# A ternary feed-forward kernel: the last tile's split and store, the first loads held, another chain for the first total, and another order of the gate's sums

## The chip, the cores and the metric

The kernel runs on the 8 cores of one Trainium2 chip, each on an eighth of the 8192 tokens; the cores exchange nothing. The time is the device time of the slowest core, in microseconds. Lower is better.

## The reference

For each token row u of 2048 numbers:

```
y = ((u @ W_b_rank @ W_b_state) through 8 butterfly factors) @ W_c_rank @ W_c_model + D_vec * u
x = layernorm(u + y)
scale(W) = mean(|W|) + 1e-8;   Q(W) = clip(round(W / scale), -1, 1) * scale
h = silu(x @ Q(W_up).T) * (x @ Q(W_gate).T)          # 8192 hidden numbers
out = layernorm(x + h @ Q(W_down).T)
```

The scale of a matrix is one number over all of its 16.8 million elements, so nothing of it can be quantised before all of it has been read and summed. Each core reads all three matrices (201 MB) twice, once for the sum and once for the products; the last eight chunks read of W_up stay in place and are read once.

## The kernel before, in words

A core holds 1024 tokens, 8 tiles of 128. Each matrix is cut in 64 chunks of 128 x 2048 float32 (1.05 MB). There is no scheduler: five programs, one per engine, are written out by hand and wait on semaphores.

Stage 1 (0 to about 242 us). SyncE loads the chunks of W_up into eight buffers `slot0` to `slot7`, with the eight tiles of u between them. ScalarE and VectorE each sum the absolute values of their share of the chunks into columns of `acc_u`. TensorE meanwhile does the small first block, and the layernormed rows land feature-major in `s_fm`. The last chunk but one is halved between the two engines; the last comes in four quarter loads with semaphores `d_l[0]` to `d_l[3]`, ScalarE summing quarters 0 and 2 and VectorE quarters 1 and 3. One product with a matrix of ones adds over the partitions, VectorE adds the 68 columns, and three small operations make the thresholds `hc`.

Stage 2 (245 to about 1130). Chunk by chunk VectorE makes the ternary tile `tern[n % 3]` in two passes (L685 and L688), TensorE multiplies it with all tokens (32 products of 128x512, PSUM buffer `ps[n % 4]`), and ScalarE applies silu. Chunks 0 to 63 are W_up, 64 to 127 W_gate. From chunk 8 on SyncE brings the chunks into three buffers `stq`, each load after the quantising of the chunk three before. For the first three it waits only for the end of stage 1's TensorE work. Beside this ScalarE reads W_gate a first time for its sum, `chunk_sum(j)`, with up to four loads under way in `sts0`, `sts1`, `slot15` and `slot14` (`gate_buf`). ScalarE issues each of these loads itself, in the program's order. Its program places two sums after each of the first seven silus, and one after most others. The two `slot` buffers also hold the rows for the last sum of the kernel, which GpSimd stores away (`z_scr`), and later the end of `hid`. VectorE adds the 64 columns after quantising chunk 63, and TensorE makes the total (`total(1)`) ahead of the products of chunk 63.

Stage 3 (to 1574): W_down in four blocks of 16 chunks. In the last block the final four chunks are looped inside the tiles, so that one tile of tokens after the other becomes complete, one every 16 products.

The tail. For each complete tile t VectorE evicts it (`evict_block(3, t)`), takes statistics, adds epsilon; ScalarE takes the root; VectorE makes the reciprocal and `nmr`. The tile's four pieces of 512 columns are normalised: for tiles 0 to 5 ScalarE does three and VectorE one (piece 0, in the wait for the next tile's root). For tiles 6 and 7 each does two, VectorE at once. SyncE stores each tile; the last in two halves of 1024 columns. SyncE waits for all nine stores.

## Time and profile before

| | us |
|---|---|
| median of 3 runs | 1583.97 |
| lowest and highest of them | 1582.93 and 1585.15 |
| the profiled execution | 1586.83 |
| its span, on core 4 (slowest of eight) | 1585.3 |
| spans of the cores | 1582.6 to 1585.3 |
| TensorE busy (share of the span) | 1410.8 (89%) |
| VectorE busy | 947.0 (60%) |
| ScalarE busy | 484.3 (31%) |
| moved by the DMA engines | 428.12 MB, mean 270 GB/s |

Each line of the profile's groups gives the line of the kernel, the engine, the operation, its tiles and count, then its busy time, the mean of one, and the idle time of the engine just before. In a timeline the first number is the start in us from the span's start, the second how long the row lasts; several instructions alike are one row (x16), and the bracket holds the idle time before it and what ended it. ACT is ScalarE, DVE VectorE, PE TensorE, POOL GpSimd, SP SyncE, and a q behind a name is its queue. The granted clock 1.00 is 2.4 GHz and 0.50 is 1.2 GHz.

### The profile page before, as it was taken

The page shows a single profiled execution, that of the slowest core. Times are in us where ns is not written, and L with a number is a line of the kernel's source. Part 1 is how long each engine was busy: PE and PEld are TensorE (multiplying, and loading weights), DVE is VectorE, ACT ScalarE, POOL GpSimd, SP SyncE. Part 2 cuts the span into 40 slices and gives each one's busy share as a digit, 9 for nine tenths or more (in the row PEclk, how much of TensorE's full clock was granted, in tenths as well). Part 3 has the DMA queues.
Part 4 walks back from the last instruction along what each step waited for, and adds up shares of the span by engine and source line. Part 5 has one row for each costly group of instructions (what it writes and reads, how often), then busy time and mean ns, then how long its engine had stood idle before and what let it go on. Part 6 is the DMA issues. An engine that isn't in the chain of part 4 may idle for free.

```text
span 1585.3 us, 17181 instructions; the slowest of 8 cores (1582.6 to 1585.3 us)
## 1 busy us (share of the span) xinstructions
PE 1410.8 (89%) x6600; PEld 656.2 (41%) x6600; DVE 947.0 (60%) x725; ACT 484.3 (31%) x527; POOL 48.9 (3%) x47
## 2 busy tenths in 40 slices
PE   7333208999999999999999999999999999999997
PEld 3222103444444444444444444444444444444443
DVE  3755536555555455556776677667655755756675
ACT  2655433644444434423333333331011010000104
POOL 1222100000000000000000000000000000000000
PEclk9666558999999999999999999999999999999998
DMA  9999999999999999669999999995556644444645
GB/s 293 337 336 334 333 331 301 335 324 325 326 320 325 326 329 306 209 193 328 327 327 327 326 327 329 320 315 195 185 183 196 192 173 153 143 155 159 202 143 213
DMA packets 62738, 428.12 MB, mean 270 GB/s; under 512 B 6577, under 2 KB 6833, under 8 KB 11969
## 3 DMA queue, kind: packets, MB, share of 16 engines
q1 hardware_dynamic: 42464, 283.13, 54.1%
q10 hardware_dynamic: 19042, 135.51, 26.1%
q0 software_dynamic: 1152, 8.39, 1.3%
q8 instruction: 53, 0.87, 0.2%
q14 instruction: 27, 0.22, 0.0%
HBM read 410.23 MB, written 16.78 MB: 269 GB/s over the span
## 4 chain that ended last, share of the span: by engine, by line
PE 86%; DMA 10%; DVE 1%; issue 1%; ACT 1%; SPq 0%; ACTq 0%; DVEq 0%
PE ps L418 56%; PE ps L427 28%; DMA slot<-w_up 6%; DMA slot<-u 3%; PE ps_u L358 1%; DMA dv_s<-d_vec 1%; ACT slot L469 1%; PE ps_u L299 0%; PE ps_f L329 0%; PE ps_r L369 0%; DVE bnst L637 0%; DVE acc_u L620 0%; DVE slot L633 0%; PE ps_s L343 0%; PE ps_y L382 0%
## 5 line engine op out<-in xcount | busy, mean ns | idle before, releaser
L418 PE MATMUL ps<-s_fm,tern 128*128 128x512 bf16 x4096 | 886.3, 380 | 1.9 <-DVE tern L688 1.9
L418 PEld LDWEIGHTS ps<-s_fm,tern 128*128 128x128 bf16 x4096 | 401.2, 98 | 486.1 <-issue 4.6
L685 DVE TENSOR_SCALAR tern<-stq,hc 128x2048 bf16<-128x2048 f32 x178 | 229.0, 1286 | 450.5 <-PE ps L418 245.0
L688 DVE SCALAR_TENSOR_TENSOR tern<-stq,hc,tern 128x2048 bf16<-128x2048 f32 x178 | 418.6, 2352 | 18.6
L427 PE MATMUL ps<-tern,hid 128*128 128x512 bf16 x1920 | 414.7, 379 | 0.0
L519 ACT ACTIVATE sts<-sts 128x2048 f32<-128x2048 f32 x96 | 183.4, 1910 | 324.6 <-DMA sts<-w_down 262.7
L427 PEld LDWEIGHTS ps<-tern,hid 128*128 128x128 bf16 x1920 | 187.8, 98 | 226.8 <-issue 0.5
L559 ACT ACTIVATE z<-z,nmr,rstd 128x512 f32<-128x512 f32 x32 | 23.0, 800 | 390.6 <-DMA z<-z_scr 390.6
L545 ACT ACTIVATE hid<-ps,hc 128x1024 bf16<-128x1024 f32 x64 | 71.1, 1114 | 142.1 <-PE ps L418 129.2
L358 PE MATMUL ps_u<-ident_s,slot 128*128 128x128 f32 x128 | 30.6, 420 | 79.8 <-DMA slot<-u 75.0
L469 ACT ACTIVATE slot<-slot 128x2048 f32<-128x2048 f32 x37 | 70.5, 1911 | 56.8 <-DMA slot<-w_up 56.8
L726 DVE SCALAR_TENSOR_TENSOR hid<-ps,hc,hid 128x1024 bf16<-128x1024 f32 x64 | 81.8, 1279 | 0.0
L519 ACT ACTIVATE slot<-slot 128x2048 f32<-128x2048 f32 x30 | 57.2, 1908 | 47.4 <-DMA slot<-w_gate 45.5
L620 DVE TENSOR_REDUCE acc_u<-slot 128x1 f32<-128x2048 f32 x22 | 50.2, 2282 | 28.2 <-DMA slot<-w_up 28.1
L358 PEld LDWEIGHTS ps_u<-ident_s,slot 128*128 128x128 f32 x128 | 24.4, 220 | 87.0 <-issue 86.4
L394 PE MATMUL ps_r<-acc_u,ones 128*128 128x68 f32 x2 | 0.7, 436 | 54.6 <-DVE acc_u L664 54.6
L280 POOL TENSOR_TENSOR slot<-slot,dvb 128x512 f32<-128x512 f32 x32 | 39.6, 1268 | 108.6 <-PE ps_u L358 108.6
L628 DVE CAST rb<-ps_r 64x128 bf16<-64x128 f32 x8 | 2.3, 283 | 52.7 <-PE ps_r L369 52.7
L427 PE MATMUL ps<-ternx,hid 128*128 128x512 bf16 x128 | 27.8, 379 | 0.0
L694 DVE SCALAR_TENSOR_TENSOR z<-ps,hc,z 128x512 f32<-128x512 f32 x32 | 22.1, 745 | 6.9 <-PE ps L427 6.9
L487 ACT CAST ufm<-ps_u 128x512 bf16<-128x512 f32 x32 | 18.6, 585 | 24.2 <-PE ps_u L358 24.1
L633 DVE TENSOR_TENSOR slot<-slot,ps_y 128x512 f32<-128x512 f32 x32 | 20.7, 684 | 8.0 <-PE ps_y L382 6.7
(88 smaller groups left out, 325.1 us busy)
## 6 DMA issues: line engine op xcount, KB each, us to landing
sts<-w_down ACTq DMA_DIRECT2D x64, 1024.0 KB, 10.1
stq<-w_down SPq DMA_DIRECT2D x64, 1024.0 KB, 5.9
slot<-w_up SPq DMA_DIRECT2D x63, 1024.0 KB, 23.7
stq<-w_gate SPq DMA_DIRECT2D x62, 1024.0 KB, 10.2
stq<-w_up SPq DMA_DIRECT2D x56, 1024.0 KB, 15.2
sts<-w_gate ACTq DMA_DIRECT2D x34, 1024.0 KB, 20.1
slot<-w_gate ACTq DMA_DIRECT2D x30, 1024.0 KB, 24.1
slot<-u SPq DMA_DIRECT2D x8, 1024.0 KB, 28.3
```

Of the source, the lines that this page charges most:

```text
L280: e.tensor_tensor(out=slot[8 + t][:, 512 * q:512 * (q + 1)], in0=slot[8 + t][:, 512 * q:512 * (q + 1)], in1=dvb[:, 512 * q:512 * (q + 1)], ...
L358: tp = e.transpose(ps_u[k % 2][:, 128 * j:128 * (j + 1)], slot[8 + t][:, 128 * c:128 * (c + 1)], ident[:])
L418: mm = e.matmul(pp[:, 512 * h:512 * (h + 1)], tern[n % 3][:, 128 * c:128 * (c + 1)], s_fm[:, T * c + 512 * h:T * c + 512 * (h + 1)], start ...
L427: mm = e.matmul(ps[t // 2][:, 512 * (t % 2):512 * (t % 2 + 1)], hid[:, T * (4 * g + k) + 128 * t:T * (4 * g + k) + 128 * (t + 1)], tern_of ...
L469: e.activation(out=(w if i < EC - RES else junk)[:], in_=w[:], func=AF.Abs, accum_out=acc_u[:, i:i + 1]).then_inc(a_wst, 1)
L519: e.activation(out=hid[:, T * (EC - 2):T * EC] if EC - 2 <= j < EC else w[:], in_=w[:], func=AF.Abs, accum_out=acc_s[:, j:j + 1]).then_inc ...
L545: e.activation(out=hid[:, T * n:T * (n + 1)], in_=ps[n % 4][:], func=AF.Silu, scale=col(0, 2)).then_inc(a_silu, 1)
L559: e.activation(out=zb[b][:, 512 * t:512 * (t + 1)], in_=zb[b][:, 512 * t:512 * (t + 1)], func=AF.Identity, scale=rstd1[:, t:t + 1], bias=n ...
L620: e.tensor_reduce(out=acc_u[:, i:i + 1], in_=slot[i % 8][:], axis=AXX, op=ALU.add, apply_absolute_value=True).then_inc(v_st, 1)
L685: e.tensor_scalar(out=dst[:, lo:hi], in0=src[:, lo:hi], scalar1=col(m, 1), scalar2=None, op0=ALU.is_lt).then_inc(v_qa, 1)
L688: e.scalar_tensor_tensor(out=dst[:, lo:hi], in0=src[:, lo:hi], scalar=col(m, 0), in1=dst[:, lo:hi], op0=ALU.is_gt, op1=ALU.subtract).then_ ...
L726: e.scalar_tensor_tensor(out=hid[:, T * i:T * (i + 1)], in0=ps[i % 4][:], scalar=col(1, 2), in1=hid[:, T * i:T * (i + 1)], op0=ALU.mult, o ...
```

## The change

Five things are changed.

1. The first three loads into `stq` wait until every sum of W_up is done.
2. The last quarter of W_up is halved again: VectorE sums 256 columns of it and ScalarE the other 256 (column 68 of `acc_u`). Once the columns 0 to 63 are there, VectorE adds them into one. TensorE then multiplies this column and the five columns of the quarters one by one with the ones, all accumulated in one PSUM column, from which the thresholds are made directly; the addition of 68 columns is gone.
3. TensorE gets products that nothing reads (`keep_awake`), six after the last but two chunk has landed, four after the last but one, one each after the products of quarters 0 and 2, three after the total. They write `ps[3]`, which is not yet in use.
4. ScalarE's gate sums: none after silu 0, one after each other, two after silu 8, 22, 44 and 54. The sums' buffers are four up to sum 55, then three, then two.
5. Tile 6 is normalised three to one like the tiles before it. ScalarE issues the store of the last half, SyncE that of the first.

The rows of TensorE's program between the small first block and the second chunk, before (`ps_r` takes the total, `acc_u` holds the partial sums, `s_fm` the tokens, `tern` the ternary chunk):

```order
L343 MATMUL ps_s0<-identb,sb1 128x128 x8
L343 MATMUL ps_s1<-identb,sb1 128x128 x8
L394 MATMUL ps_r<-acc_u,ones 128x68
L418 MATMUL ps0<-s_fm,tern0 128x512 x32
L418 MATMUL ps1<-s_fm,tern1 128x512 x32
```

and of the change:

```order
L340 MATMUL ps_s1<-identb,sb1 128x128 x8
L393 MATMUL ps3<-s_fm,identb 128x512 x10
L400 MATMUL ps_r<-accr,ones 128x1
L406 MATMUL ps_r<-acc_u,ones 128x1
L393 MATMUL ps3<-s_fm,identb 128x512
L406 MATMUL ps_r<-acc_u,ones 128x1 x2
L393 MATMUL ps3<-s_fm,identb 128x512
L406 MATMUL ps_r<-acc_u,ones 128x1
L410 MATMUL ps_r<-acc_u,ones 128x1
L393 MATMUL ps3<-s_fm,identb 128x512 x3
L434 MATMUL ps0<-s_fm,tern0 128x512 x32
```

One product over 68 columns became six over one column, with fifteen filling products around them.

The end of VectorE's program, from tile 6's factors to tile 7's first piece, before (`ost6` and `ost7` are the output tiles, `z0` and `z1` their first two pieces):

```order
L757 TENSOR_SCALAR nmr<-mv,rstd 128x1
L740 TENSOR_SCALAR ost6<-z0,mv,rstd 128x512
L740 TENSOR_SCALAR ost6<-z1,mv,rstd 128x512
L694 SCALAR_TENSOR_TENSOR z3<-ps3,hc,z3 128x512
L701 BN_STATS bnst<-z3 128x6
L748 BN_AGGR mv<-bnst 128x2
L750 TENSOR_SCALAR sqv<-mv 128x1
L755 RECIPROCAL rstd<-sqv 128x1
L757 TENSOR_SCALAR nmr<-mv,rstd 128x1
L740 TENSOR_SCALAR ost7<-z0,mv,rstd 128x512
```

and of the change:

```order
L779 TENSOR_SCALAR nmr<-mv,rstd 128x1
L716 SCALAR_TENSOR_TENSOR z3<-ps3,hc,z3 128x512
L723 BN_STATS bnst<-z3 128x6
L770 BN_AGGR mv<-bnst 128x2
L772 TENSOR_SCALAR sqv<-mv 128x1
L762 TENSOR_SCALAR ost6<-z0,mv,rstd 128x512
L777 RECIPROCAL rstd<-sqv 128x1
L779 TENSOR_SCALAR nmr<-mv,rstd 128x1
L762 TENSOR_SCALAR ost7<-z0,mv,rstd 128x512
L762 TENSOR_SCALAR ost7<-z1,mv,rstd 128x512
```

Tile 6's piece 1 left VectorE (ScalarE has it), and its piece 0 stands behind tile 7's eviction and statistics.

ScalarE's program where the gate's sums begin, before (`acc_s` takes the sums, `hid` the silu of the chunk in `ps0`, `ps1`, ...):

```order
L511 DMA slot14<-w_gate 128x2048
L519 ACTIVATE sts0,acc_s<-sts0 128x2048
L511 DMA sts0<-w_gate 128x2048
L519 ACTIVATE sts1,acc_s<-sts1 128x2048
L511 DMA sts1<-w_gate 128x2048
L545 ACTIVATE hid<-ps0,hc 128x1024
L519 ACTIVATE slot15,acc_s<-slot15 128x2048
L511 DMA slot15<-w_gate 128x2048
L519 ACTIVATE slot14,acc_s<-slot14 128x2048
L511 DMA slot14<-w_gate 128x2048
L545 ACTIVATE hid<-ps1,hc 128x1024
```

and of the change:

```order
L531 DMA slot14<-w_gate 128x2048
L563 ACTIVATE hid<-ps0,hc 128x1024
L563 ACTIVATE hid<-ps1,hc 128x1024
L539 ACTIVATE sts0,acc_s<-sts0 128x2048
L531 DMA sts0<-w_gate 128x2048
L563 ACTIVATE hid<-ps2,hc 128x1024
L539 ACTIVATE sts1,acc_s<-sts1 128x2048
L531 DMA sts1<-w_gate 128x2048
L563 ACTIVATE hid<-ps3,hc 128x1024
```

Where four sums stood ahead of the silu of `ps1`, none does now, and each later one waits for a silu.

The diff:

```diff
@@ -73,7 +73,7 @@
     identb = EN(nc.sbuf_tensor("identb", [128, 128], BF16))
     ones = EN(nc.sbuf_tensor("ones", [128, 128], F32))
     hc = EN(nc.sbuf_tensor("hc", [128, 12], F32))
-    acc_u = EN(nc.sbuf_tensor("acc_u", [128, 68], F32))
+    acc_u = EN(nc.sbuf_tensor("acc_u", [128, 69], F32))
     acc_s = EN(nc.sbuf_tensor("acc_s", [128, 2 * EC], F32))
     accr = EN(nc.sbuf_tensor("accr", [128, 4], F32))
     bnst = EN(nc.sbuf_tensor("bnst", [128, TT * 24], F32))
@@ -166,7 +166,7 @@
     gate_buf = [sts[0], sts[1], slot[15], slot[14]]
 
     def sum_buf(j):
-        return j % 4 if j < 60 else j % 2
+        return j % 4 if j < 56 else (j - 56) % 3 if j < 62 else j % 2
 
     def sum_use(j):
         return len([i for i in range(j) if sum_buf(i) == sum_buf(j)]) + 1
@@ -233,6 +233,8 @@
 
             for n in stq_chunks:
                 if n == RES:
+                    e.wait_ge(v_st, len(vec) + 3)
+                    e.wait_ge(a_wst, len(sca) + 4)
                     e.wait_ge(t_y, 4 * TT)
                     e.wait_ge(t_sT, 2 * TT)
                     e.wait_ge(t_r, TT)
@@ -252,16 +254,11 @@
                     e.wait_ge(*mm_done(177))
                     load_z(3)
             for t in range(TT - 1):
-                e.wait_ge(a_o, 3 * (t + 1) if t < TT - 2 else 3 * (TT - 2) + 2)
-                e.wait_ge(v_o, t + 1 if t < TT - 2 else TT)
+                e.wait_ge(a_o, 3 * (t + 1))
+                e.wait_ge(v_o, t + 1)
                 e.dma_start(out=out[128 * t:128 * (t + 1), :], in_=ost[t][:]).then_inc(d_out, 16)
-            for half in range(2):
-                if half:
-                    e.wait_ge(a_o, 3 * (TT - 2) + 4)
-                else:
-                    e.wait_ge(v_o, TT + 2)
-                e.dma_start(out=out[128 * (TT - 1):128 * TT, 1024 * half:1024 * (half + 1)],
-                            in_=ost[TT - 1][:, 1024 * half:1024 * (half + 1)]).then_inc(d_out, 16)
+            e.wait_ge(v_o, TT + 1)
+            e.dma_start(out=out[128 * (TT - 1):128 * TT, 0:1024], in_=ost[TT - 1][:, 0:1024]).then_inc(d_out, 16)
             e.wait_ge(d_out, 16 * (TT + 1))
 
 
@@ -389,10 +386,29 @@
                 e.matmul(into[:, 0:1], ones[:], accr[:, m:m + 1], start=True, stop=True).then_inc(t_h, 1)
 
 
-            e.wait_ge(v_st, len(vec) + 3)
-            e.wait_ge(a_wst, len(sca) + 3)
-            e.matmul(ps_r[:, 0:68], ones[:], acc_u[:, 0:68], start=True, stop=True).then_inc(t_h, 1)
             e.wait_ge(a_sT, 2 * TT)
+
+            def keep_awake(k):
+                for i in range(k):
+                    e.matmul(ps[3][:, 0:512], identb[:], s_fm[:, 512 * i:512 * (i + 1)], start=True, stop=True)
+
+            e.wait_ge(d_w[5], 16 * 8)
+            keep_awake(6)
+            e.wait_ge(d_w[6], 16 * 8)
+            keep_awake(4)
+            e.wait_ge(v_red, 1)
+            e.matmul(ps_r[:, 0:1], ones[:], accr[:, 0:1], start=True, stop=False)
+            for q in range(4):
+                if q % 2:
+                    e.wait_ge(v_st, len(vec) + 2 + q // 2)
+                else:
+                    e.wait_ge(a_wst, len(sca) + 2 + q // 2)
+                e.matmul(ps_r[:, 0:1], ones[:], acc_u[:, 64 + q:65 + q], start=False, stop=False)
+                if q % 2 == 0:
+                    keep_awake(1)
+            e.wait_ge(a_wst, len(sca) + 4)
+            e.matmul(ps_r[:, 0:1], ones[:], acc_u[:, 68:69], start=False, stop=True).then_inc(t_h, 1)
+            keep_awake(3)
 
             for n in range(2 * EC):
 
@@ -506,6 +522,10 @@
                 e.wait_ge(d_l[q], 16)
                 e.activation(out=junk[:, 1024 + 256 * q:1536 + 256 * q], in_=slot[7][:, 512 * q:512 * (q + 1)],
                              func=AF.Abs, accum_out=acc_u[:, 64 + q:65 + q]).then_inc(a_wst, 1)
+            e.wait_ge(d_l[3], 16)
+            e.wait_ge(a_wst, len(sca) + 1)
+            e.activation(out=junk[:, 0:256], in_=slot[7][:, 1792:2048], func=AF.Abs,
+                         accum_out=acc_u[:, 68:69]).then_inc(a_wst, 1)
 
             def load_sum(j):
                 e.dma_start(out=gate_buf[sum_buf(j)][:], in_=sum_src(j)).then_inc(d_s[sum_buf(j)], 16)
@@ -531,20 +551,18 @@
             load_sum(2)
             e.wait_ge(d_st[6], 16)
             load_sum(3)
-            chunk_sum(0)
-            chunk_sum(1)
-            j = 2
+            j = 0
             for n in range(EC):
                 e.wait_ge(t_mm, n + 1)
                 if n == 0:
                     e.wait_ge(v_h, 3)
                 if 32 <= n < 56 and n % 4 == 0:
                     e.wait_ge(d_st[n // 4 - 8], 16)
-                if n >= 56 and n % 4 == 0:
-                    e.wait_ge(a_st, 60 if n == 56 else EC)
+                if n in (56, 60, 62):
+                    e.wait_ge(a_st, {56: 56, 60: 62, 62: EC}[n])
                 e.activation(out=hid[:, T * n:T * (n + 1)], in_=ps[n % 4][:], func=AF.Silu,
                              scale=col(0, 2)).then_inc(a_silu, 1)
-                for _ in range(2 if n < 7 else 0 if n in (16, 24, 32, 40, 48) else 1):
+                for _ in range(0 if n == 0 else 2 if n in (8, 22, 44, 54) else 1):
                     if j < EC:
                         chunk_sum(j)
                         j += 1
@@ -563,10 +581,12 @@
                 e.wait_ge(v_ve, TT + t + 1)
                 e.activation(out=sqv[:, t:t + 1], in_=sqv[:, t:t + 1], func=AF.Sqrt).then_inc(a_sq, 1)
                 e.wait_ge(v_rs, 2 * TT + 2 * (t + 1))
-                for n in (1, 2, 3) if t < TT - 2 else (2, 3):
+                for n in (1, 2, 3) if t < TT - 1 else (2, 3):
                     e.activation(out=ost[t][:, 512 * n:512 * (n + 1)], in_=zb[n][:, 512 * t:512 * (t + 1)],
                                  func=AF.Identity, scale=rstd[:, t:t + 1],
                                  bias=nmr[:, t:t + 1]).then_inc(a_o, 1)
+            e.wait_ge(a_o, 3 * (TT - 1) + 2)
+            e.dma_start(out=out[128 * (TT - 1):128 * TT, 1024:2048], in_=ost[TT - 1][:, 1024:2048]).then_inc(d_out, 16)
 
 
         @block.vector
@@ -659,9 +679,13 @@
             e.wait_ge(d_w[6], 16 * 8)
             e.tensor_reduce(out=acc_u[:, 62:63], in_=slot[6][:, 0:1024], axis=AXX,
                             op=ALU.add, apply_absolute_value=True).then_inc(v_st, 1)
+            e.wait_ge(v_st, len(vec) + 1)
+            e.wait_ge(a_wst, len(sca) + 1)
+            e.tensor_reduce(out=accr[:, 0:1], in_=acc_u[:, 0:64], axis=AXX, op=ALU.add).then_inc(v_red, 1)
             for q in (1, 3):
                 e.wait_ge(d_l[q], 16)
-                e.tensor_reduce(out=acc_u[:, 64 + q:65 + q], in_=slot[7][:, 512 * q:512 * (q + 1)], axis=AXX,
+                e.tensor_reduce(out=acc_u[:, 64 + q:65 + q],
+                                in_=slot[7][:, 512 * q:1024 if q == 1 else 1792], axis=AXX,
                                 op=ALU.add, apply_absolute_value=True).then_inc(v_st, 1)
 
             def threshold(m, total):
@@ -675,9 +699,7 @@
                 e.wait_ge(v_h, 3 * m + 3)
 
             e.wait_ge(t_h, 1)
-            e.tensor_reduce(out=accr[:, 0:1], in_=ps_r[:, 0:68], axis=AXX, op=ALU.add).then_inc(v_red, 1)
-            e.wait_ge(v_red, 1)
-            threshold(0, accr)
+            threshold(0, ps_r)
 
             def quant(n, lo=0, hi=CH):
 
@@ -749,14 +771,14 @@
                 e.wait_ge(v_ag, TT + t + 1)
                 e.tensor_scalar(out=sqv[:, t:t + 1], in0=mv[:, 2 * t + 1:2 * t + 2], scalar1=EPS,
                                 scalar2=None, op0=ALU.add).then_inc(v_ve, 1)
-                if 0 < t < TT - 1:
+                if t:
                     normalise(t - 1, 0)
                 e.wait_ge(a_sq, TT + t + 1)
                 e.reciprocal(out=rstd[:, t:t + 1], in_=sqv[:, t:t + 1]).then_inc(v_rs, 1)
                 e.wait_ge(v_rs, 2 * TT + 2 * t + 1)
                 e.tensor_scalar(out=nmr[:, t:t + 1], in0=mv[:, 2 * t:2 * t + 1], scalar1=rstd[:, t:t + 1],
                                 scalar2=-1.0, op0=ALU.mult, op1=ALU.mult).then_inc(v_rs, 1)
-                if t >= TT - 2:
+                if t == TT - 1:
                     normalise(t, 0)
                     normalise(t, 1)
 
```

## Rows read from the trace of the kernel before

**Rows 1.** The page's costliest groups, its first line

```profile
L418 PE MATMUL ps<-s_fm,tern 128*128 128x512 bf16 x4096 | 886.3, 380 | 1.9 <-DVE tern L688 1.9
```

**Rows 2.** The timeline of core 4 from 237 to 251

```profile
237.25 1.22 DVE L660 TENSOR_REDUCE acc_u<-slot 128x1 f32<-128x1024 f32 x1 [4.51 <-DMA slot<-w_up]
...
240.62 0.63 ACT L507 ACTIVATE junk<-slot 128x512 bf16<-128x512 f32 x1 [1.57 <-DMA slot<-w_up]
...
241.97 0.69 DVE L664 TENSOR_REDUCE acc_u<-slot 128x1 f32<-128x512 f32 x1 [2.54 <-DMA slot<-w_up]
...
242.91 0.67 PE L394 MATMUL ps_r<-acc_u,ones 128*128 128x68 f32 x2 [54.63 <-DVE acc_u L664]
243.68 0.23 DVE L678 TENSOR_REDUCE accr<-ps_r 128x1 f32<-128x68 f32 x1 [1.03 <-PE ps_r L394]
244.02 0.15 DVE L669 TENSOR_SCALAR hc<-accr 128x1 f32<-128x1 f32 x1
...
245.50 16.66 PE L418 MATMUL ps<-s_fm,tern 128*128 128x512 bf16 x68 [1.93 <-DVE tern L688]
...
250.94 2.35 DVE L688 SCALAR_TENSOR_TENSOR tern<-slot,hc,tern 128x2048 bf16<-128x2048 f32 x1
```

**Rows 3.** The same timeline of core 5, its quarters 2 and 3

```profile
240.17 0.63 ACT L507 ACTIVATE junk<-slot 128x512 bf16<-128x512 f32 x1 [1.86 <-DMA slot<-w_up]
...
240.85 0.69 DVE L664 TENSOR_REDUCE acc_u<-slot 128x1 f32<-128x512 f32 x1 [0.67 <-DMA slot<-w_up]
```

**Rows 4.** Windows: length, PE, PEld, DVE, ACT, POOL, PEclk, DMA, GB/s

```profile
185.00:190.00 5.00, 1.86 (x16) 1.62 (x16) 3.57 (x3) 0.72 (x1) 0.00 (x0) 0.50 0.98 334
245.00:250.00 5.00, 4.50 (x13) 1.69 (x14) 4.69 (x8) 0.00 (x0) 1.19 (x2) 0.58 1.00 357
```

**Rows 5.** Windows of the stage with up chunks and gate sums

```profile
270.00:630.00 360.00, 360.00 (x1670) 163.21 (x1669) 190.10 (x105) 169.81 (x167) 6.26 (x6) 1.00 0.99 324
630.00:680.00 50.00, 50.00 (x233) 22.70 (x232) 23.17 (x14) 17.71 (x19) 0.00 (x0) 1.00 0.64 210
```

**Rows 6.** Waits after 320, then the timeline around the gate's total

```profile
DVE tern L685 <- DMA stq<-w_up: 55.9, 17, 5.9
...
663.00 1.90 ACT L519 ACTIVATE hid<-sts 128x2048 bf16<-128x2048 f32 x1
...
672.57 0.21 DVE L721 TENSOR_REDUCE accr<-acc_s 128x1 f32<-128x64 f32 x1
...
682.44 0.28 PE L389 MATMUL ps<-accr,ones 128*128 128x1 f32 x2
```

**Rows 7.** Landing times of the seven whole stores, then of the two halves

```profile
DMA to landing us min/median/max: 3.9/4.0/5.4
...
DMA to landing us min/median/max: 4.8/5.2/5.6
```

**Rows 8.** The timeline of core 4 at the end

```profile
1546.23 27.79 PE L427 MATMUL ps<-ternx,hid 128*128 128x512 bf16 x128
...
1570.74 0.75 DVE L694 SCALAR_TENSOR_TENSOR z<-ps,hc,z 128x512 f32<-128x512 f32 x1 [0.40 <-PE ps L427]
...
1573.89 1.52 ACT L567 ACTIVATE ost<-z,nmr,rstd 128x512 f32<-128x512 f32 x2 [0.68 <-DVE nmr L757]
1574.62 0.74 DVE L694 SCALAR_TENSOR_TENSOR z<-ps,hc,z 128x512 f32<-128x512 f32 x1
...
1576.63 0.15 DVE L750 TENSOR_SCALAR sqv<-mv 128x1 f32<-128x1 f32 x1
...
1577.59 0.99 DVE L740 TENSOR_SCALAR ost<-z,mv,rstd 128x512 f32<-128x512 f32 x2
...
1578.66 1.03 SPq L263 DMA_DIRECT2D out<-ost  x2
```

**Rows 9.** Windows of the tail

```profile
1575.00:1579.00 4.00, 0.00 (x0) 0.00 (x0) 2.77 (x8) 1.84 (x4) 0.00 (x0) 0.75 1.02 397
1579.00:1584.00 5.00, 0.00 (x0) 0.00 (x0) 0.00 (x0) 0.28 (x1) 0.00 (x0) 0.50 1.01 235
```

## The prediction, made before the changed kernel ran

> **What bounds the kernel now.** I read the costliest groups of the page first. L418, the products of the up and gate halves, is busy 886.3 us and idle before itself only 1.9, the wait for the first piece of `tern` [rows 1]; L427, the second projection, runs on behind it without a hole. The timeline gives the two ends: products start at 245.50 [rows 2] and end at 1546.23 + 27.79 = 1574.02 [rows 8]. So three stretches can move the time: the chain from the last byte of W_up to the first product, a stall if a load or a sum comes too late in the first 64 chunks, and the tail after the last product. Only these are priced. The profiled execution took 1586.83 us for a span of 1585.3; the median of the runs shown is 1583.97, so 2.9 less. My terms are differences within that execution, and I put them on the median.
>
> **The front: chain of totals.** The last quarter lands just ahead of VectorE's sum, 241.97, and the thresholds begin at 244.02: 2.05 us [rows 2]. They are 0.69 for the sum, 0.25 to the product, 0.67 for the pair of weight loads and products, 0.10, and 0.34 for the second sum and its hand-over. The change (a) halves the last sum: 1024 elements cost VectorE 1.22 and 512 cost 0.69 [rows 2], so 256 about 0.42; ScalarE takes 1.90 for 2048 [rows 6] and 0.63 for 512 [rows 2], so 256 about 0.42, and some 0.1 more until its accumulator is read. Saved: 0.2 to 0.27. (b) It drops the sum of 68 columns from the chain: 0.34 saved. (c) It puts two products behind the last sums instead of one. A float32 product is two instructions; with one column a pair took 0.28 at the high clock [rows 6], with 68 columns 0.67 at the low one [rows 2]. The second pair so costs 0.3 to 0.6. (d) In front of the last two it puts a 512-column product of no use, 0.43 at the low clock (twice 0.216; 128 products took 27.79 at the high one [rows 8]). It starts when ScalarE's sum of quarter 2 is in: landing + 0.73 + 0.25 + 0.6, and ends 0.43 later, 2.0 after quarter 2 landed. The last sum can be used 0.65 after quarter 3. So (d) is hidden where the two quarters are 1.35 apart or more, as on this core (240.62 and 241.97) [rows 2]; on core 5 they are 0.68 apart [rows 3] and it would hold the total back 0.65. Sum for the chain: -0.1 where it is hidden, +0.5 where not. I take +0.1, with -0.4 and +0.6 as ends. The three more filling products behind the total (1.3 us at the low clock) lie beside thresholds and first `tern` piece, which take 1.9 from the end of the total to the first product [rows 2], 1.6 after the change: just covered; each 0.1 beyond would be paid.
>
> **The front: held loads.** SyncE now issues the first three `stq` loads only when all sums of W_up are in, behind the four quarter loads. The last full chunk landed at 237.25, the last quarter at 241.97: 4.7 us for 1.05 MB, which at 324 GB/s is 3.2 [rows 2, 5]. The excess is 1.5. If it is bandwidth given to `stq` data, the hold returns it; if it is that the last chunk comes in 2 KB rows, nothing returns. I take -0.7, half; ends 0 and -1.5. The first `stq` chunk is quantised only after chunk 5's products, 245.5 + 6 x 6.9 + 0.9 = 287.8, so 45 us after the new issue; nothing waits for it. ScalarE's gate loads and GpSimd's two stores queue with it, and silu of chunk 0 comes after the fourth gate load; TensorE needs it at chunk 4, 281.
> The Trainium skill ("DMA: Bandwidth & Descriptors", section "Two DMAs through the same engine are not ordered") says that within one queue of one DMA engine descriptors start in order. By that rule the `stq` rows could not get ahead of the quarters on their own engine, and the term would be the 0 end; the row of 4.7 us for 3.2 us of bytes leaves room for both.
>
> **The front: clock.** The granted clock was 0.50 through 185 to 190 although 16 short products ran there for 1.86 us, and 0.58 on the mean of 245 to 250 [rows 4]: 1.2 GHz until about 249.2, 2.4 GHz from there. The first nine products cost 0.43 instead of 0.216, 1.9 in all, and chunk 1 begins at 254.3. But its tile is not ready before 250.94 + 2.35 = 253.3 [rows 2], so at most -0.9 is to be had. The change feeds TensorE six 512-column products after chunk 61 (2.6 us) and four after chunk 62 (1.7 us), with a hole of 0.6 to 0.9 between, then only single columns for 3 us before the total. The rise of before came after unbroken products from 245.50 on, and the short burst at 186 brought none; the hole and the thin stretch speak for no rise that lasts to the first product. I take 0.
>
> **The gate sums.** ScalarE did up to two sums after each of the first silus; now none after silu 0, one after each other, two after silu 8, 22, 44 and 54, so that sum 63 follows silu 60. The DMA engines were busy 0.99 at 324 GB/s from 270 to 630 and 0.64 at 210 from 630 to 680 [rows 5]. One gate chunk and one up chunk per 6.91 us is 2.1 MB, 6.47 us at that rate; with the eight stores of 1 MB the need is 7.0 until chunk 39. The change leaves half of the DMA idle from about 262 to 289, some 14 us of work, but 18 us of idle time (0.36 of 50) lie at the end. The bytes fit. VectorE waited 55.9 us for up chunks in 17 waits, the longest 5.9 [rows 6]; with three `tern` tiles it may be some 10 us late (13.8 for two chunks less 3.65 of quantising) before TensorE starves, and no more loads are under way at once than before. Sum 63 moves from 663.0 to about 670.1 and ends at 672.2, just ahead of the reduce, which came at 672.57 and whose total TensorE takes at 682.44 [rows 6]: 9.5 us of cover. The term is 0. If this cover were used up, TensorE would stall one for one.
>
> **The tail.** Tile 6 is now shared three to one. VectorE drops the second piece and does its one piece in tile 7's wait for the root. Tile 7's eviction came at 1574.62, behind the two pieces; tile 6's came at 1570.74, after a wait of 0.40 for TensorE, and a tile takes 3.45 (16 products of 0.216), so 1574.19 is possible [rows 8]. All of tile 7 thus moves 0.43 forward: VectorE's two pieces end at 1578.15 instead of 1578.58. Against it, tile 6's store waits for VectorE's piece, which now ends at 1576.8 (1574.19 plus the 2.01 from the eviction to the variance's addition and 0.08, then about 0.54, the larger half of 0.99): issue 1576.95, where ScalarE's end at 1573.89 + 1.52 allowed 1575.5 [rows 8]. ScalarE's third piece ends at 1576.1, before the root of tile 7 at 1576.45, and costs nothing. Is the tail bound by engines or by transfers? The DMA engines were busy 1.02 and 1.01 of the time from 1575 to 1584, at 397 and then 235 GB/s [rows 9]. By transfers, then. Tile 5's store (issued about 1573.45; the first bytes came 0.7 later) runs to 1576.8, tile 6's to 1579.4, the halves at 235 GB/s for 4.5 us to 1583.9. After the change tile 6's first bytes come at 1577.65, a hole of 0.85, and the rest shifts: +0.85. The other end is that the last half is held by nothing but its own issue, 1578.95 (1579.4 less 0.43), and lands as the quickest store did, 3.9 later: 1582.9 where it was 1579.4 + 4.8 = 1584.2, so -1.3 [rows 7, 8]. Nearest to the row of full DMA is the first; I take +0.6.
> The Trainium skill (the same page, "Issuing engines are not separate DMA queues") says that transfers issued by several engines share the same 16 DMA engines, so only issue time is saved. By it ScalarE's store gains the 0.33 that SyncE needed between the halves, and no bandwidth.
>
> **Sum.** +0.1 - 0.7 + 0 + 0 + 0.6 = 0.0 on 1583.97: 1584.0.
>
> **The rivals.**
> A, the front lands whole: the hold returns 1.5, the clock rises early (0.9), and the total's pairs run at the high clock (-0.4), the tail stays even: -2.8, 1581.2. For it: the 1.5 us excess; against it: the hole between the fillers.
> B, slower: the gate's total comes late. Place: `total(1)` ahead of chunk 63. All 14 us of DMA time given up early are missing when three and then two buffers feed the sums, less the 9.5 of cover: +4.5, 1588.5. It decides once sum 63 ends after 681.9. Against it: 18 us of idle DMA at the end, and 20 us of lead for each load.
> C, a small loss: the hold returns nothing, the filler holds the total back 0.6, and the tail pays its 0.85: +1.5, 1585.4.
> D, the fillers do not do what they are put in for (the clock stays low): this is within my forecast.
>
> **How the numbers follow.** Forecast 0.58, A 0.22, B 0.05, C 0.15. A measurement of this kernel tells some 0.2%, 3.2 us, from no change. Faster by more needs A and the tail's other end together: 0.08. Slower: B and a part of runs that vary: 0.07. Same: 0.85. Range 1581.2 to 1586.0; the forecast's own is 1582.8 to 1585.2.
>
> **What would show it.** Right: landings of chunk 62 and the last quarter some 4 us apart; granted clock 0.50 until after the first product; no new hole in the products; sum 63 near 670; a DMA share below 0.9 around 1577 and tile 6's store issued 1.4 after ScalarE is done. Wrong: clock 1.00 at the first product, a wait of TensorE for `accr`, or last stores landing within 4.0 us.

## The result, and the profile of the changed kernel

The changed kernel took 1578.89 us (median of 6 runs, 1577.43 to 1579.32) against 1583.52 for the kernel before in the same rounds (6 runs, 1582.93 to 1585.15): a ratio of 0.9969 with a 95% interval of 0.9958 to 0.9979. It is faster by 4.6 us, 0.3%. I had forecast 1584.0 and a range from 1581.2 to 1586.0; the time lies below it, and below my rival A, on the side to which I gave 0.08. In some executions the cores of one die or of both show a lower granted clock and the time is longer; the ratios, and the differences in us that are said to be by the ratio, leave these out, the medians printed for the runs do not. Below, a core's number is that of the profiled execution, in which core 3 is the slowest.

The page of the changed kernel, core 3, its first line and two of its costliest groups (busy time and mean ns of one after the bar, then idle time ahead):

```profile
span 1577.4 us, 17245 instructions; the slowest of 8 cores (1573.9 to 1577.4 us)
...
L434 PE MATMUL ps<-s_fm,tern 128*128 128x512 bf16 x4096 | 886.2, 379 | 0.3 <-DVE tern L710 0.3
...
L393 PE MATMUL ps<-s_fm,identb 128*128 128x512 bf16 x15 | 7.2, 618 | 44.0 <-DMA slot<-w_up 44.0
```

The first group answers to [rows 1]: the same work, 886.2 us, and the wait for the first piece of `tern` has gone from 1.9 to 0.3, because filling products (the second group) now stand there. Nothing in this core's stream tells where 4.6 us come from. So the two ends again, and this time on every core.

The front. The timeline of core 3 (start, length, engine, line, operation, idle time before it and who ended it):

```profile
231.95 1.22 DVE L680 TENSOR_REDUCE acc_u<-slot 128x1 f32<-128x1024 f32 x1 [3.23 <-DMA slot<-w_up]
...
233.96 0.63 ACT L523 ACTIVATE junk<-slot 128x512 bf16<-128x512 f32 x1 [0.21 <-DMA slot<-w_up]
...
234.62 0.42 DVE L687 TENSOR_REDUCE acc_u<-slot 128x1 f32<-128x256 f32 x1 [0.46 <-DMA slot<-w_up]
...
235.65 0.59 PE L393 MATMUL ps<-s_fm,identb 128*128 128x512 bf16 x1
...
236.31 0.57 PE L410 MATMUL ps_r<-acc_u,ones 128*128 128x1 f32 x2
...
236.99 0.16 DVE L693 TENSOR_SCALAR hc<-ps_r 128x1 f32<-128x1 f32 x1 [1.95 <-PE ps_r L410]
...
238.48 23.86 PE L434 MATMUL ps<-s_fm,tern 128*128 128x512 bf16 x102 [0.30 <-DVE tern L710]
```

The same rows of core 4, which has the clock high:

```profile
234.41 0.42 DVE L687 TENSOR_REDUCE acc_u<-slot 128x1 f32<-128x256 f32 x1 [0.42 <-DMA slot<-w_up]
234.83 0.38 PE L393 MATMUL ps<-s_fm,identb 128*128 128x512 bf16 x1
...
235.19 0.36 PE L410 MATMUL ps_r<-acc_u,ones 128*128 128x1 f32 x2
...
235.66 0.16 DVE L693 TENSOR_SCALAR hc<-ps_r 128x1 f32<-128x1 f32 x1 [0.83 <-PE ps_r L410]
```

Against [rows 2] three things are to be seen. The last quarter follows chunk 62 after 2.67 us (234.62 less 231.95) where it was 4.72. From there to the thresholds (`hc`) core 3 takes 2.37 where it was 2.05: the chain got longer here, and the filler at 235.65 stands right ahead of the last total. On core 4 the filler takes 0.38, the total 0.36, and the step 1.25. And the first product begins 3.86 after the last quarter on core 3 (3.53 before) and 2.74 on core 4.

One caution about the start. Chunk 62 is in use at 231.95 here and at 237.25 in [rows 2]; of that, some 4 us were there before anything that the change touches, as W_up's chunks came later in that one execution of before. In all later profiles, those included that contain this part unchanged, chunk 62 came between 228 and 234. The profiled execution of before was 3.3 us above its median. So I don't subtract the two timelines' times of day, only differences within each, and sizes in us come from runs on one chip.

On core 4 the clock stays high under the real products too. Windows of core 4:

```profile
236.00:238.00 2.00, 1.07 (x6) 0.32 (x4) 1.72 (x5) 0.00 (x0) 1.25 (x2) 1.00 0.58 98
238.00:240.00 2.00, 1.77 (x8) 0.64 (x8) 1.80 (x3) 0.00 (x0) 0.00 (x0) 1.00 1.04 311
```

The last number but two is the granted clock, 1.00. TensorE is no longer the engine that is late here, it waits for `tern` instead, 1.3 us in 3 waits, and the stream from first to last product is 1327.7 us, where the cores with the low clock at that point have 1327.9 to 1328.6. Core 5 is like core 4; on cores 1 and 6, where the clock was high at the totals too, it was down to a mean of 0.62 and 0.65 over the first 4 us of products.

The windows of core 3, in the columns of [rows 4]:

```profile
270.00:630.00 360.00, 360.00 (x1670) 163.22 (x1669) 190.08 (x105) 168.03 (x165) 5.86 (x6) 1.00 0.98 322
630.00:680.00 50.00, 50.00 (x235) 22.82 (x234) 23.32 (x18) 19.60 (x19) 0.00 (x0) 1.00 0.69 228
...
1570.00:1571.00 1.00, 0.00 (x0) 0.00 (x0) 1.00 (x3) 0.82 (x2) 0.00 (x0) 0.50 0.55 229
1571.00:1572.00 1.00, 0.00 (x0) 0.00 (x0) 0.00 (x0) 0.70 (x1) 0.00 (x0) 0.50 1.02 418
...
1574.00:1575.00 1.00, 0.00 (x0) 0.00 (x0) 0.00 (x0) 0.00 (x0) 0.00 (x0) 0.50 1.01 307
```

The gate sums' bytes fit as they did [rows 5]: 0.98 against 0.99, then 0.69 against 0.64. The waits after 320 and the timeline around the gate's total, which answer to [rows 6], are

```profile
DVE tern L707 <- DMA stq<-w_up: 13.0, 4, 3.5
```

```profile
662.80 1.90 ACT L539 ACTIVATE hid<-sts 128x2048 bf16<-128x2048 f32 x1
...
665.40 0.21 DVE L743 TENSOR_REDUCE accr<-acc_s 128x1 f32<-128x64 f32 x1
...
675.28 0.28 PE L386 MATMUL ps<-accr,ones 128*128 128x1 f32 x2
...
1571.08 0.33 SPq L261 DMA_DIRECT2D out<-ost  x1
1571.78 0.35 ACTq L589 DMA_DIRECT2D out<-ost  x1
```

VectorE waited for up chunks 13.0 us in 4 waits instead of 55.9 in 17 (over the eight cores 0 to 13.0 instead of 7.1 to 80.1), and the total is taken 9.7 us after the reduce. The last two rows are the halves of the last store; they land 5.7 and 5.3 us after issue (5.2 at the median in [rows 7]). The tail's windows show the hole that I forecast, 0.55 of DMA share at 1570, and behind it 418 to 307 GB/s where [rows 9] have 235. Over the eight cores the time from the last product to the end is 9.99 to 10.53, and was 9.58 to 11.32 in before.

What I had not looked at are the other cores of before. The waits and the timeline of TensorE on core 1 of the kernel before:

```profile
PE ps L418 <- ACT hid L545: 2.4, 3, 1.7
```

```profile
332.37 1.91 ACT L519 ACTIVATE sts<-sts 128x2048 f32<-128x2048 f32 x1 [5.29 <-DMA sts<-w_gate]
...
334.89 1.11 ACT L545 ACTIVATE hid<-ps,hc 128x1024 bf16<-128x1024 f32 x1 [0.51 <-PE ps L418]
...
336.26 14.08 PE L418 MATMUL ps<-s_fm,tern 128*128 128x512 bf16 x64 [1.68 <-ACT hid L545]
```

ScalarE waits 5.29 us for a gate chunk, does its sum, and only then the silu that frees TensorE's `ps`; TensorE stands still for 1.68. Cores 1, 2 and 6 lose 2.4, 0.8 and 2.3 us in this way between 320 and 350, core 4, the one whose stream I read, nothing. In the changed kernel no core has such a wait. One caution: these waits come and go between executions. `add_tail` below has this part of the kernel as it was, and in its profiled execution no core has one.

### The profile page after: what moved, and what is told of

It is laid out like the page before. It is cut to its first block, busy times and chain, and to the rows that moved or that the text cites. A ratio compares the mean times of both kernels' runs of the same rounds, so it can differ in the third digit from the quotient of the medians.

```text
span 1577.4 us, 17245 instructions; the slowest of 8 cores (1573.9 to 1577.4 us)
## 1 busy us (share of the span) xinstructions
PE 1420.5 (90%) x6625; PEld 660.6 (42%) x6625; DVE 947.2 (60%) x724; ACT 485.0 (31%) x530; POOL 48.8 (3%) x47
## 4 chain that ended last, share of the span: by engine, by line
PE 88%; DMA 8%; DVE 2%; issue 1%; ACT 0%; SPq 0%; POOL 0%; ACTq 0%; DVEq 0%; POOLq 0%
PE ps L434 56%; PE ps L443 28%; DMA slot<-u 5%; DMA slot<-w_up 3%; PE ps_u L355 1%; DMA dv_s<-d_vec 1%; DVE bnst L657 1%; DVE acc_u L640 1%; PE ps_u L296 0%; PE ps_f L326 0%; DVE slot L653 0%; PE ps_r L366 0%; PE ps L393 0%; PE ps_s L340 0%; PE ps_y L379 0%
## 5 line engine op out<-in xcount | busy, mean ns | idle before, releaser
L434 PE MATMUL ps<-s_fm,tern 128*128 128x512 bf16 x4096 | 886.2, 379 | 0.3 <-DVE tern L710 0.3
L539 ACT ACTIVATE slot<-slot 128x2048 f32<-128x2048 f32 x30 | 57.3, 1908 | 24.1 <-DMA slot<-w_gate 23.4
L393 PE MATMUL ps<-s_fm,identb 128*128 128x512 bf16 x15 | 7.2, 618 | 44.0 <-DMA slot<-w_up 44.0
```

The costliest lines, as they stand in the source:

```text
L434: mm = e.matmul(pp[:, 512 * h:512 * (h + 1)], tern[n % 3][:, 128 * c:128 * (c + 1)], s_fm[:, T * c + 512 * h:T * c + 512 * (h + 1)], start ...
L539: e.activation(out=hid[:, T * (EC - 2):T * EC] if EC - 2 <= j < EC else w[:], in_=w[:], func=AF.Abs, accum_out=acc_s[:, j:j + 1]).then_inc ...
```

## Experiments

Each was timed in 5 rounds beside the kernel before on the same chip. Four groups of four; the kernel before took 1581.59, 1583.04, 1581.29 and 1581.82 in them, up to 1.8 us apart, so only ratios go across groups.

### One part at a time

`add_hold`, the kernel before with the held `stq` loads alone:

```diff
                 if n == RES:
+                    e.wait_ge(v_st, len(vec) + 3)
+                    e.wait_ge(a_wst, len(sca) + 3)
```

> The kernel before with only the first three stq loads held until the sums of W_up are in. Theory S (the gain is a sum of several fronts, the hold among them): the last quarter of W_up lands about 1.7 us sooner after chunk 62 (before: 4.2 on the mean of the cores, after: 2.6), so the time falls by 1.2 to 2.0 us against before. Theory G (nearly all of the gain comes from the gate sums, which made the silu late and TensorE wait in cores 1, 2 and 6 of before): 0 to 0.5 us. Theory H (the hold is all): 4 us or more.

1588.50 against 1581.59, 1.0039 (1.0026 to 1.0052): slower by 6.2 us by the ratio. The last quarter did come sooner, 2.65 to 2.94 after chunk 62 in every core. What was lost is in the stream. The waits of TensorE on core 0, then the timeline:

```profile
PE ps L420 <- ACT hid L547: 8.0, 2, 6.2
```

```profile
250.56 6.88 ACTq L513 DMA_DIRECT2D slot<-w_gate  x2
257.55 1.91 ACT L521 ACTIVATE sts<-sts 128x2048 f32<-128x2048 f32 x1 [24.43 <-DMA z_scr<-slot]
...
260.06 1.91 ACT L521 ACTIVATE sts<-sts 128x2048 f32<-128x2048 f32 x1 [0.51 <-ACT sts L521]
...
263.91 1.11 ACT L547 ACTIVATE hid<-ps,hc 128x1024 bf16<-128x1024 f32 x1
...
305.45 1.91 ACT L521 ACTIVATE sts<-sts 128x2048 f32<-128x2048 f32 x1 [4.39 <-DMA sts<-w_gate]
...
307.96 1.11 ACT L547 ACTIVATE hid<-ps,hc 128x1024 bf16<-128x1024 f32 x1 [0.51 <-PE ps L420]
...
309.33 1.02 PE L420 MATMUL ps<-s_fm,tern 128*128 128x512 bf16 x4 [1.76 <-ACT hid L547]
```

ScalarE's third and fourth gate load wait until `z` is stored (24.43 us of idle time behind a DMA of `z_scr`). Two sums of gate chunks come first, the first silu only at 263.91, and after each silu two more sums. Each sum asks for a new gate chunk of 1 MB, so that the DMA engines were busy 1.00 at 335 GB/s from 264 to 290; then sums wait for their loads, 2.7 and 4.4 us, a silu stands behind each, and TensorE stops. The other seven cores show it too, with 0.5 to 7.5 us.

The full DMA alone does not stop TensorE. The windows of core 0, of `add_hold`, of `add_tail` (the old order of the sums without the hold), and of `hold_gate` (the hold with the new order, both below):

```profile
264.00:290.00 26.00, 26.00 (x122) 11.82 (x121) 13.84 (x8) 21.62 (x22) 0.00 (x0) 1.00 1.00 335
264.00:290.00 26.00, 26.00 (x123) 11.77 (x121) 13.03 (x8) 21.11 (x23) 0.00 (x0) 1.00 0.99 335
264.00:290.00 26.00, 26.00 (x122) 11.79 (x121) 13.03 (x8) 13.59 (x15) 0.00 (x0) 1.00 0.70 223
```

`add_tail` has the same 335 GB/s and no wait for a silu. What the hold adds is a later first silu: 24.0 to 28.9 us behind the first product over the eight cores of `add_hold` (21.4 to 23.4 in before, 21.8 to 24.3 in `add_tail`). The five cores with 27 or more lose 5.3 to 8.0, the three with 24 to 25 lose 0.5 to 2.1. A late first silu alone does not do it either: in the changed kernel it stands at 20.2 to 25.4, and nothing waits.

`add_gate`, the new order of the gate sums alone (`sum_buf` as in the change's diff, and):

```diff
-            chunk_sum(0)
-            chunk_sum(1)
-            j = 2
+            j = 0
...
-                for _ in range(2 if n < 7 else 0 if n in (16, 24, 32, 40, 48) else 1):
+                for _ in range(0 if n == 0 else 2 if n in (8, 22, 44, 54) else 1):
```

> The kernel before with only the new order of the gate sums and their buffers. Theory S: TensorE's waits for silu (2.4, 0.8 and 2.3 us in cores 1, 2 and 6 of before) go, and the time, which is that of the slowest core, falls by 1.0 to 2.0 us. Theory G: by 3.5 us or more. Theory H: nothing, within 0.5 us.

1580.98, 0.9997 (0.9988 to 1.0006). No core waits for a silu any more, and the stream is 1328.1 to 1328.8 us on all, where it was 1328.5 to 1331.5. No time can be told from that alone. With this order the DMA engines are far from full from 264 to 290, a share of 0.44 to 0.63 over the cores, 0.97 to 1.01 in before and the three other runs with the old order. In this kernel the tails were long, 11.3 to 11.7 on six cores.

`add_chain`, the chain of totals without any filler: quarter 3 shared by VectorE and ScalarE, six single-column products into `ps_r`, thresholds read from `ps_r`:

```diff
-            e.matmul(ps_r[:, 0:68], ones[:], acc_u[:, 0:68], start=True, stop=True).then_inc(t_h, 1)
+            e.matmul(ps_r[:, 0:1], ones[:], accr[:, 0:1], start=True, stop=False)
+            for q in range(4):
...
+                e.matmul(ps_r[:, 0:1], ones[:], acc_u[:, 64 + q:65 + q], start=False, stop=False)
+            e.matmul(ps_r[:, 0:1], ones[:], acc_u[:, 68:69], start=False, stop=True).then_inc(t_h, 1)
```

> The kernel before with only the new chain of totals (halved last quarter, six single-column products, thresholds from the accumulated column), without any filling product. My prediction's working: without the filler that can hold the total back, -0.1 us, up to -0.4; from the traces of after, landing to thresholds is then about 1.95 to 2.05 us instead of 2.05, since two pairs of products run at the low clock. Theory S: 0 to -0.5. Rival (the chain is a main part): -1.0 or more.

1580.94, 0.9997 (0.9989 to 1.0006). The chain is shorter by 0.35 to 0.4 us, 1.66 to 1.71 instead of 2.05, and six cores wait for a silu, up to 4.1 us in all on core 6. The stream there took 1334.2.

`add_tail`, the new tail alone:

```diff
-                if 0 < t < TT - 1:
+                if t:
                     normalise(t - 1, 0)
...
-                for n in (1, 2, 3) if t < TT - 2 else (2, 3):
+                for n in (1, 2, 3) if t < TT - 1 else (2, 3):
...
+            e.dma_start(out=out[128 * (TT - 1):128 * TT, 1024:2048], in_=ost[TT - 1][:, 1024:2048]).then_inc(d_out, 16)
```

> The kernel before with only the new tail: tile 6 three to one, last half stored by ScalarE. My prediction's working: tile 6's store issues 1.45 us later, the DMA engines idle 0.85, the time grows by 0.6 (-1.3 to +0.85). Theory S, from the traces (end of the products to end of span is 10.35 before and 10.3 after on the mean of the cores): within 0.4 us of before. A rival by issue times alone: -0.4 or better.

1581.18, 0.9998 (0.9988 to 1.0007). Tails of 9.97 to 10.52, and no wait of TensorE for a silu on any core, with the old order of the sums.

So three parts are each worth nothing that can be told (each interval leaves room for 1 us or more) and the fourth costs 6.2 us, while the whole gains 4.6. The parts don't add up; at least two of them act together. The hold makes the first silu late while the gate loads fill the DMA, and the gate order takes the crowd of loads away. Which half of the new order does it, no sum ahead of silu 0 or one behind each silu in place of two, was not separated.

### Hold and gate order together, and the whole without a part

`hold_gate`: the two edits of `add_hold` and `add_gate`.

> The kernel before with the hold and the new order of the gate sums together, nothing else. The hold alone cost 6.9 us, with TensorE waiting up to 6.2 us for a silu. Theory P (the hold is worth its 1.9 us of earlier landing only if the gate sums leave ScalarE free for the silus): no wait of TensorE for silu above 0.5 us, the products take 1328.5 us as with the gate order alone, the last quarter lands 2.7 after chunk 62, and the time falls by 2 to 3 us against before. Theory Q (the held loads themselves are late or the DMA is short whatever the order): the time stays 2 us or more above before.

1580.89 against 1583.04, 0.9984 (0.9975 to 0.9993): faster by 2.5 us by the ratio, 8.7 better than the hold alone. The timeline of ScalarE, core 0:

```profile
250.55 9.33 ACTq L513 DMA_DIRECT2D slot<-w_gate  x2
...
261.32 2.12 ACT L545 ACTIVATE hid<-ps,hc 128x1024 bf16<-128x1024 f32 x2
263.33 1.91 ACT L521 ACTIVATE sts<-sts 128x2048 f32<-128x2048 f32 x1
...
275.94 1.11 ACT L545 ACTIVATE hid<-ps,hc 128x1024 bf16<-128x1024 f32 x1 [3.58 <-PE ps L420]
```

The fourth gate load is as late as it was in `add_hold`, later even. But the silus of chunks 0 and 1 are the first thing behind it, the sums follow one by one, and by 275.94 ScalarE is ahead and waits 3.58 us for TensorE. No core has a wait of TensorE for a silu. The last quarter follows chunk 62 after 2.65 to 2.68 in six cores (3.2 and 3.3 in two).

`no_awake`: the changed kernel without its filling products.

```diff
-            e.wait_ge(d_w[5], 16 * 8)
-            keep_awake(6)
-            e.wait_ge(d_w[6], 16 * 8)
-            keep_awake(4)
...
-                if q % 2 == 0:
-                    keep_awake(1)
...
-            keep_awake(3)
```

> The changed kernel without any of the fifteen filling products. In the changed kernel the time from the last quarter to the thresholds was 1.25 where the clock had risen, 2.2 to 2.4 where it had not; the chain without fillers took 1.66 in every core. Theory F (the time is that of the slowest core, which is one with the low clock, so the fillers bring nothing or cost up to 0.7): the time is that of the changed kernel less 0 to 0.7 us. Rival (the early clock is a main part of the gain): 0.8 us or more above the changed kernel.

1579.21 against 1583.04, 0.9974 (0.9964 to 0.9985).

`no_tail`: the changed kernel with the tail of the one before (the diff of `add_tail` backwards).

> The changed kernel with the tail of before. End of products to end of span: 10.3 us with the new tail alone, 11.3 with the old tail in the run with only the gate order, where all cores end within 1 us of each other, 9.6 to 11.3 in before. Theory T (the new tail is worth 0.9 us where the cores end together): the tail takes 11.3 and the time is 0.7 to 1.1 above the changed kernel. My prediction's working (it costs 0.6): 0.6 below it.

1578.66, 0.9972 (0.9961 to 0.9983).

`after_again`: the changed kernel as it is, so that these stand beside it on one chip.

> The changed kernel, unchanged, beside the three others on the same chip, as their yardstick. 4.6 us below before (ratio 0.9969 with 0.9958 to 0.9979) if the first result holds; by the sum of the parts seen so far (hold 1.9, chain and clock 0.4 to 0.8, silu waits gone 0.5 to 1, tail 0 to 0.9) 3.0 to 4.5.

1579.22, 0.9972 (0.9961 to 0.9983), a drop of 3.8 us between the medians. It repeats the result, and neither the fillers nor the tail, taken away alone, is worth a measurable part of it: without the one 1579.21, without the other 1578.66.

### The tail's own question, and the fillers made whole

In the tail a hole in the DMA was paid for by quicker stores behind it. Either ScalarE's issue of the last half did that (a second queue), or the store of tile 6, which now starts 1.4 us later and no longer lies over tile 5's.

`one_queue`: the changed kernel, its last half issued by SyncE.

```diff
-            e.wait_ge(a_o, 3 * (TT - 1) + 2)                     # ScalarE
-            e.dma_start(out=out[128 * (TT - 1):128 * TT, 1024:2048], in_=ost[TT - 1][:, 1024:2048]).then_inc(d_out, 16)
+            e.wait_ge(a_o, 3 * (TT - 1) + 2)                     # SyncE, behind the first half
+            e.dma_start(out=out[128 * (TT - 1):128 * TT, 1024:2048], in_=ost[TT - 1][:, 1024:2048]).then_inc(d_out, 16)
```

> The changed kernel with the last half stored by SyncE again, behind the first half on one queue; the split of tile 6 stays three to one. With the tail of before, the last 1.05 MB moved at 172 to 287 GB/s; with the new tail at 350 to 406 (windows of 1 us). Theory W (the two queues make the halves fast): the halves move at 170 to 300 GB/s, and with the hole that the later store of tile 6 leaves the tail takes 11 us or more. Theory X (the later store of tile 6 makes them fast, since they no longer meet it): they move at 350 or more as in the changed kernel, and the tail takes 10.0 to 10.5.

1577.95 against 1581.29, 0.9980 (0.9971 to 0.9988). Its tails are 10.01 to 10.66. The windows of core 4:

```profile
1569.00:1570.00 1.00, 0.00 (x0) 0.00 (x0) 1.00 (x3) 0.77 (x2) 0.00 (x0) 0.50 0.49 205
1570.00:1574.00 4.00, 0.00 (x0) 0.00 (x0) 0.05 (x1) 0.75 (x2) 0.00 (x0) 0.50 1.00 380
```

`two_queues`: tile 6 split two to two and stored early as before, ScalarE issuing the last half.

```diff
+                e.wait_ge(a_o, 3 * (t + 1) if t < TT - 2 else 3 * (TT - 2) + 2)
+                e.wait_ge(v_o, t + 1 if t < TT - 2 else TT)
...
-                for n in (1, 2, 3) if t < TT - 1 else (2, 3):
+                for n in (1, 2, 3) if t < TT - 2 else (2, 3):
```

> The changed kernel with the split of before (tile 6 two to two, its store 1.45 us earlier), but the last half stored by ScalarE. Theory W: no hole ahead of tile 6's store, the halves at 350 GB/s or more, the tail 9.4 to 9.8 us instead of 10.1, the time 0.3 to 0.7 below the changed kernel. Theory X: the halves at 170 to 300 GB/s, the tail 11 or more as in before.

1577.90, 0.9978 (0.9968 to 0.9987). Tails of 9.56 to 11.56, six of them above 10.6. The windows of core 4:

```profile
1567.00:1569.00 2.00, 0.00 (x0) 0.00 (x0) 1.29 (x4) 1.32 (x3) 0.00 (x0) 0.50 1.05 410
...
1569.50:1574.00 4.50, 0.00 (x0) 0.00 (x0) 0.00 (x0) 0.00 (x0) 0.00 (x0) 0.50 0.89 224
...
1571.00:1572.00 1.00, 0.00 (x0) 0.00 (x0) 0.00 (x0) 0.00 (x0) 0.00 (x0) 0.50 1.03 176
```

The quick halves come with the late store of tile 6, whoever issues them: 380 GB/s behind a hole with one queue, 224 with two queues and the store early. These two stretches do not lie alike in their tails; counted from 3.5 to 8.5 us after the last product on every core, `one_queue` moved 353 to 385 GB/s and the changed kernel 358 to 393, `two_queues` 266 to 349 and before 267 to 341. Why stores that lie over each other fall to a lower rate, on some cores half, while the engines count as busy was not shown. And neither version ends the kernel sooner than the other: 1577.95 and 1577.90.

`fillers`: unbroken fillers, and none between the totals.

```diff
-            e.wait_ge(d_w[5], 16 * 8)
-            keep_awake(6)
+            e.wait_ge(d_w[4], 16 * 8)
+            keep_awake(8)
+            e.wait_ge(d_w[5], 16 * 8)
+            keep_awake(8)
...
-                if q % 2 == 0:
-                    keep_awake(1)
```

> The changed kernel with the fillers moved: eight after chunk 60, eight after chunk 61 (instead of six), four after chunk 62 as now, none between the quarters. In the changed kernel the clock had risen before the total in 3 to 5 of 8 cores, and a filler behind quarter 2 held the total back 0.7 us in the others. Theory F: with unbroken fillers for 6.6 us all cores show the high clock before the total, from the last quarter to the thresholds it takes 1.25 in every core, and the slowest core gains 0.7 to 1.1. Rival: the clock falls again in the thin stretch, 1.66 to 1.9 in most cores, 0 to 0.5 gained.

1576.81, 0.9973 (0.9963 to 0.9984). The timeline and then the windows of core 5:

```profile
222.26 5.79 PE L393 MATMUL ps<-s_fm,identb 128*128 128x512 bf16 x16 [39.92 <-DMA slot<-w_up]
...
231.91 0.42 DVE L687 TENSOR_REDUCE acc_u<-slot 128x1 f32<-128x256 f32 x1 [0.65 <-DMA slot<-w_up]
...
233.16 0.16 DVE L693 TENSOR_SCALAR hc<-ps_r 128x1 f32<-128x1 f32 x1 [0.83 <-PE ps_r L410]
```

```profile
222.00:225.00 3.00, 2.73 (x7) 1.05 (x8) 2.29 (x1) 0.00 (x0) 0.00 (x0) 0.50 1.02 335
...
228.00:231.00 3.00, 1.55 (x9) 0.83 (x8) 1.87 (x3) 1.86 (x4) 0.00 (x0) 1.00 0.70 260
...
234.00:237.00 3.00, 2.35 (x6) 0.87 (x7) 2.77 (x6) 0.00 (x0) 1.25 (x2) 0.50 0.98 396
```

After 5.79 us of products without a gap the granted clock is 1.00, and 1.25 lie between last quarter and thresholds, on seven of eight cores. But it is back at 0.50 from 234 on, when the real products begin at 234.65, and stays there until after 240. On this core the high clock bought 0.8 us in the totals and not the first chunk: its stream takes 1329.5, where cores 4 and 5 of the changed kernel, in which the clock was still high at the first product, have 1327.7. There what one stretch gives the next takes back. `fillers` lies 1.1 us below `one_queue` and `two_queues` here, but the changed kernel itself did not run in this group; `fillers_again` below puts the two side by side.

`both`: `two_queues` and `fillers` in one kernel.

> The two edits together, the split of before with two queues and the moved fillers: by the sum of the two theories W and F 1.0 to 1.8 us below the changed kernel; if neither holds, the same as it or 1 above.

1577.52, 0.9975 (0.9966 to 0.9985). Nothing above either.

### The sum by steps, on one chip

`hold_gate_chain`: `hold_gate` and `add_chain` together, no fillers, the old tail. `hold_gate_tail`: `hold_gate` and `add_tail` together, the old chain. `after_third` is the changed kernel and `fillers_again` the kernel `fillers`, for a comparison beside it.

> The kernel before with hold, gate order and the new chain of totals without fillers; the tail of before. Hold and gate order alone took 2.5 us off; with chain and tail 4.1. Theory C (the chain is worth what it shortens from landing to thresholds, 0.15 to 0.4, now that no silu wait swallows it; the tail is worth nothing): 2.6 to 3.0 below before, and the 1.6 is then within the noise. Theory D (the tail is worth its 0.9 where cores end together): 2.7 to 3.0 here, and 3.4 with the tail instead.

1578.73 against 1581.82, 0.9980 (0.9971 to 0.9989).

> The kernel before with hold, gate order and the new tail; the chain of totals of before. Theory C: 2.5 below before, as hold and gate order alone. Theory D: the tail takes 10.3 in all cores, where hold and gate order alone showed up to 11.46, and the time is 3.2 to 3.6 below before.

1579.20, 0.9983 (0.9974 to 0.9992).

> The changed kernel, the yardstick on this chip: 3.8 to 4.6 below before.

1578.02, 0.9974 (0.9964 to 0.9984).

> The changed kernel with the moved fillers (eight, eight, four, none between the quarters) beside the changed kernel on one chip. Seven of eight cores had the high clock and 1.25 us from last quarter to thresholds, and the median was 1.1 below that of the changed kernel with one queue. If the early clock in every core is worth what it shortens the slowest core: 0.7 to 1.1 below the changed kernel; if the slowest core is set by the loads alone: within 0.3.

1577.88, 0.9977 (0.9968 to 0.9987).

Hold and gate order carry 0.0016 of the ratio (2.5 us); against `hold_gate`, which ran in another group, the chain adds some 0.0004 (0.6 us) and the tail 0.0001, both within the intervals. Added to the 0.0016, chain and tail make 0.0021; the kernel that holds just these parts, `no_awake`, was measured at 0.0026 in its own group, and the whole change at 0.0026 to 0.0031. The last 0.0005 to 0.0010, 0.8 to 1.6 us, are assigned to nothing. Two comparisons within a group say that they are not all noise: `hold_gate` took 1580.89 and `no_awake` 1579.21 side by side, so chain and tail together were worth 1.7; and `hold_gate_chain`, which lacks tail and fillers, took 1578.73 beside 1578.02 for the whole, 0.7 more, though the lack of either alone cost nothing. Whether one of these two stands in for the other was not shown. The unbroken fillers don't beat the change, 1577.88 and 1578.02, though they have the high clock on nearly every core; no version that I ran is shown to beat the changed kernel.

## Why the prediction was wrong, step by step

**Hold and gate order, each priced by itself: the step that failed.** My sum has -0.7 for the held loads and 0 for the gate sums, -0.7 for the pair; measured, the pair is worth 2.5 us. Neither is a matter of its own. The gate order alone is indeed worth nothing that can be told (0.9997), and the hold alone costs 6.2, by way of the gate loads, sums and silus that stand in ScalarE's one program. I had written of the held chunk that nothing waits for it, and in the next sentence that the silu of chunk 0 comes after the fourth gate load, and put no price on that. My first paragraph names a stall from a late load or sum among the three stretches; I put it at 0 after reading core 4, where there is none, while cores 1, 2 and 6 had 0.8 to 2.4 us of it in the same execution. With the old gate order an earlier first product can run into such waits: in the profiled execution of `add_chain`, whose chain is 0.4 shorter, six cores had up to 4.1 us of them. In `add_tail`, with the front as it was, there were none, so what they cost the kernel before in its median is not shown. I had counted the new order only as bytes given up early that might be missing at the end (rival B). That part was right: counted from the first product, sum 63 begins after 424.3 us (662.80 less 238.48), where I had 424.6, and the total has 9.7 us of cover, where I had 9.5.

**The held loads: right mechanism, mis-sized.** Within the pair the term that I had too small is this one. I took -0.7 with an end at -1.5. The gap between chunk 62 and the last quarter went from a mean of 4.45 over the eight cores to 2.77 (2.63 to 3.07), so by -1.7, past my end: I had set the floor at 3.2 us with 324 GB/s, a rate of another stretch, and 1.05 MB in 2.67 us are 393. The two ratios with the new gate order agree with that in the time, 0.9997 without the hold and 0.9984 with it, 0.0013 or 2.1 us, though they come from two groups and their intervals still overlap. The Trainium skill ("DMA: Bandwidth & Descriptors", section "Two DMAs through the same engine are not ordered") says that descriptors of one queue start in order on one engine, which I had read as the 0 end. The measured 1.7 us decides: the loads issued behind did delay the quarters. No rival of mine let one part act through another.

**The chain: right in its mechanism.** (a) and (b) less (c) come to -0.35 to -0.4 without a filler in `add_chain` (1.66 to 1.71 for 2.05; my sum for it was -0.1, and its end -0.4), and to -0.1 to -0.35 in `no_awake` and `hold_gate_chain` (1.71 to 1.93), where the quarters come closer together. (d) came too, a little smaller: with the quarters 0.66 apart on core 3 the filler holds the total back, 2.37 where `no_awake` has 1.91 on the same core with its quarters 0.64 apart, so 0.46 where I had 0.65. The last pair of one column took 0.57 at the low clock and 0.36 at the high one. For the time I had +0.1, and the runs give about -0.6, within the interval.

**The clock: half missed.** I had said that the hole and the thin stretch speak for no rise. In 2 to 4 of the eight cores of the changed kernel, in its three profiles, the clock did rise before the total, and the chain took 1.25 to 1.29; in most of the others it stayed low and the chain took 2.2 to 2.4. In 6 of these 9 cores it was still 1.00 through the first 4 us of real products, which I had named as a sign of being wrong. The time does not follow, as `no_awake` is as fast. The slowest core sets it, and the slowest core of each of the three profiles is one with the low clock. For the slowest core rival D is what happened.

**The tail: wrong by its size.** I took +0.6 for a hole of 0.85 us in a DMA-bound stretch. The hole is there (share 0.55 at 1570), the store of tile 6 is late as I had it, but the rate of 235 GB/s that I carried over from [rows 9] is not a constant of the tail: behind the hole the halves ran at 418 to 307. Measured, the tail is worth nothing that can be told: 0.9984 without it and 0.9983 with it beside the old chain, in two groups, and in the whole 1578.66 without it and 1579.22 with it, in one. The Trainium skill ("DMA: Bandwidth & Descriptors", section "Issuing engines are not separate DMA queues") says that issuing from several engines saves only issue time; `one_queue` agrees, with halves as quick from one queue as the changed kernel's from two.

**Sum.** The sizes measured, by the ratios: hold and gate order -2.5, chain -0.6, tail and fillers 0 within the intervals, together -3.1 of the 4.1 to 4.9 that the change brings (0.0026 to 0.0031). I had 0.0. The largest part of my error, 1.8, is in the pair that I priced apart; 0.7 is the chain's, 0.6 the tail's, and 1.0 to 1.8 us stay open. Another 0.45 of the way from 1584.0 to the measured time is no step of mine: the kernel before had 1583.97 in the runs that I put my terms on and 1583.52 beside the changed kernel. Of my rivals A came nearest, with the whole hold and an even tail, but without a word on the gate sums that let the hold pay.

## What to carry to other kernels

Read the waits of the bounding engine on all cores, and in more than one execution: three cores had waits of 0.8 to 2.4 us that the core I read had not, and in another run of the same part no core had any. Such a wait can swallow a gain ahead of it, since the kernel ends with its slowest core. Where one edit makes a load start later or sooner, look for the in-order engine whose buffers depend on it, and price the two edits together; here one alone lost 6.2 us, the other alone gained nothing that could be told, and both gained 2.5. A rate of the DMA taken from one stretch is not a floor for another.

## What the runs showed of the hardware that I had not expected

Here loads of one queue delayed those ahead of them: 1 MB in four quarters landed 1.7 us sooner (a mean of 2.77 us after the chunk ahead in place of 4.45) when three 1 MB loads behind it were not yet issued. Stores that lie over each other moved 266 to 349 GB/s from 3.5 to 8.5 us after the last product in `two_queues`, and 358 to 393 in the changed kernel, where the store of tile 6 is issued 1.4 us later, with a DMA share of 0.96 to 1.01 in both; the engines' busy share does not tell the two apart. The granted clock rose to 1.00 under fillers with a hole in 2 to 4 cores of eight, under unbroken ones in seven, and on core 5 of `fillers` it had fallen to 0.50 again when the real products began.
